# Attention block on eight cores: heads 0 and 1 projected together by block of x, value pairs ahead of the moves

## The chip, the cores and the metric

The kernel runs on all 8 cores of one Trainium2 chip, two dies of four cores (0 to 3 and 4 to 7). The 16 images are shared out, two to a core, and every core runs the same program on its own data. The metric is the device time in microseconds of the slowest core.

## The reference

```python
N_HEADS = 8
B, C, H, W = x.shape                 # 16, 512, 32, 32
S, d_k = H * W, C // N_HEADS         # 1024, 64
xr = x.reshape(B, C, S).transpose(0, 2, 1)
qkv = (xr @ w_qkv + b_qkv).reshape(B, S, N_HEADS, 3 * d_k)
q, k, v = jnp.split(qkv, 3, axis=-1)
attn = jnp.einsum('bihd,bjhd->bijh', q, k) * d_k ** -0.5
attn = jax.nn.softmax(attn, axis=2)
out = jnp.einsum('bijh,bjhd->bihd', attn, v).reshape(B, S, C)
out = out @ w_proj + b_proj
return out.transpose(0, 2, 1).reshape(B, C, H, W) + x
```

All arrays are float32; w_qkv is 512 x 1536, w_proj 512 x 512.

## The kernel before

**Splitting.** TensorE works on the fp32r type. To keep float32's accuracy each operand is held as a high part (a ScalarE copy into fp32r) and a low part (the difference from the original, by VectorE or GpSimd), and a product is the sum of high x high, high x low and low x high. With the 512 channels in KT = 4 blocks of 128, one projection into one PSUM bank is NT = 12 matmuls, in the order of TERMS: for each block k the terms (0,0), (0,1), (1,0), where the first digit is the weights' part and the second that of x.

**Tiling.** x of one image lies in xs[0] and xs[1] (high and low) as 4 blocks of 128 channels by 1024 positions, each in two halves of 512 (NH = 2, called n). For a head, project_qk gives q and k (128 rows) of one half of the positions, 12 matmuls of 512 columns. project_v gives the values of two tiles of 128 positions for four heads ("value pair"), 24 matmuls of 256 columns; four value pairs (V0 = 4) cover an image for heads 0 to 3. ScalarE copies a bank with the bias into qk_h or v_hl (qk_high, v_high), VectorE forms the low part from the same bank (qk_low, v_low), and only then is the bank free. SyncE then moves the head's rows by five DMAs (move_head) into k1, q1, k2, where they have the layout that the scores need.

**Two stages.** A start-up stage, written out by hand for each engine, goes up to the loop over units: 64 units (8 heads x 8 tiles) per image, where unit U computes two 128 x 512 score blocks (L641, L643), their exponentials (L832, L835), their low parts on GpSimd (L1102), and the weighted values of the unit before (L559, L561); between them stand matmuls of the next heads' projections (L512) and values (L528), and the row maxima of a head six units ahead (first_scores L539, maximum L921). The maxima are moved by DMA into row 0 of q2 (move_max, L313), so that the scores come out less their maximum. Before the loop the six first maxima (MAX0 = 6) must be there; four of them (EARLY = 4) come from early_scores (L569, L571), which reads copies of head 0 made by VectorE (L959, L960) and needs no moves. The other two come from first_scores and need the moves.

**Order around the change.** Every engine has its own queue and the order in it is that of the code; semaphores join them.
- TensorE: 18 warm-up matmuls; head 0 by block k and half n into the banks ps_o and acc; head 1's first half into ps_g; early_scores 0 and 1; head 1's second half into st[2]; early_scores 2 and 3; value pairs 0 and 1 into ps_o and acc, each when the low part of the bank's head-0 half is done (l_done); then the wait for the moves (moved[0]); first_scores 4, value pair 2 into ps_g (wait for l_done 3), first_scores 5, value pair 3 into ps_o; waits for l_done 4 and max_done 6; the loop.
- ScalarE: high parts of w0 and x, w_high_v(0), both qk_high of head 0, then weights 1, 2 and 3, each behind its DMA; then the wait for moved[0]; both qk_high of head 1; v_high 0 to 3; the loop.
- VectorE: low parts of weights and of x's first half; the copies for early_scores; qk_low of head 0; maxima 0 to 3; qk_low of head 1; v_low 0 to 3, with maximum 4 behind v_low 0 and maximum 5 behind v_low 1; the loop.
- GpSimd: three memsets, the low parts of x's second half (L1080), the low parts of the value weights 0 and 1 (L1085), row 0 of k2 (which gives "ready"), the low parts of q/k weights 1 to 3 (L1072); the loop.
- SyncE issues every DMA: w0 in halves (L342) with the eight x chunks (L347), all biases of q and k (L371, "bqk", 1024 elements of four bytes), w1, w2, and, behind the low parts of x's first half, w3; then, behind l_done 2, the five moves of head 0 (L306); then four move_max; the loop. In the loop's unit 0 it moves head 1, in unit 1 it loads the value biases and those of the output.

The weights w1 to w3 are 768 KB each (two heads' q, k, v columns), a move is 256 KB.

Of the kernel before, what the change touches and what calls it, by code (L numbers as in the profile page):

```python
# [5 lines left out]
def attention_kernel(nc, x, w_qkv, b_qkv, w_proj, b_proj, out):  # L6
# [116 lines left out]
    with ctx:  # L123
# [84 lines left out]
        v_banks = [ps_o, acc, ps_g, ps_o]  # L208
# [19 lines left out]
        x_low_first = [sem(f"x_low_first{n}") for n in range(NH)]  # L228
        k_copied = sem("k_copied")
# [70 lines left out]
        def _(sp):  # L300
# [70 lines left out]
            sp.dma_start(bqk[:], bq[0:P, :], allow_slow_non_contiguous=True).then_inc(bqk_loaded, 16)  # L371
            for j in (1, 2):
                load_w(j, ALL_K, w_loaded[j])

            sp.wait_ge(x_low_first[0], KT)
            load_w(3, ALL_K, w_loaded[3])

            sp.wait_ge(l_done, 2)
            move_head(0)
# [5 lines left out]
            def body(B):  # L385
                b, at = B.b, B.at
                for U in range(UNITS):
# [21 lines left out]
                    if U == 1 and B.first:  # L409
                        bvv = b_qkv.rearrange("(k a c) -> a c k", a=2, c=3 * D)  # L410
# [97 lines left out]
        def _(pe):  # L508
# [69 lines left out]
            for k in range(KT):  # L578
                for n in range(NH):
                    for e in range(k * NT // KT, (k + 1) * NT // KT):  # L580
                        _, i, j = TERMS[e]
                        if i:
                            pe.wait_ge(wqk_low[0], k // HALF_K + 1)
                        elif j:
# [5 lines left out]
                    if k == KT - 1:  # L590
                        mm.then_inc(qk_done, 1)

            project_qk(qk_banks[2], 0, 1, 0, range(NT)).then_inc(qk_done, 1)
# [5 lines left out]
            project_qk(qk_banks[3], 0, 1, 1, range(NT)).then_inc(qk_done, 1)  # L599
# [3 lines left out]

            for j in range(2):
                pe.wait_ge(wv_low[j], 1)
            for pair in range(2):
                pe.wait_ge(l_done, pair + 1)
                first_v(pair)
            pe.wait_ge(moved[0], 16 * MOVES)
            for it in range(EARLY, MAX0):  # L610
                pe.wait_ge(max_done, it - 1)
                first_scores(0, it, s1_banks[it % 2]).then_inc(s1_done, 1)
                if it == EARLY:
                    pe.wait_ge(l_done, 3)
                else:
                    pe.wait_ge(vl_done, 1)
                first_v(it - 2)
# [131 lines left out]
        def _(act):  # L749
# [52 lines left out]
            for j in (2, 3):  # L802
                act.wait_ge(w_loaded[j], 16)
                w_high_qk(j, ALL_K)
                w_high_v(j)

            act.wait_ge(moved[0], 16 * MOVES)
            act.wait_ge(s1_done, EARLY)
            for n in range(NH):
                act.wait_ge(qk_done, n + 3)  # L810
                qk_high(1, n, qk_banks[n + 2])
            for i in range(V0):
                act.wait_ge(v_done, i + 1)
                v_high(i, v_banks[i])

# [3 lines left out]
            def body(B):  # L819
                b, at = B.b, B.at  # L820
                for U in range(UNITS):
# [15 lines left out]
                    if kind == "qk" and e == span - 1:  # L837
                        head, n = divmod(i, 2)
# [58 lines left out]
        def _(dve):  # L897
# [66 lines left out]
            for it in range(EARLY):  # L964
                dve.wait_ge(s1_done, it + 1)
                maximum(it, s1_banks[it % 2])
# [183 lines left out]
```

## Time and profile before

| | us |
|---|---|
| median of 3 runs | 513.88 (513.83 to 515.83) |
| the profiled execution | 514.57 |
| its span on the slowest core (core 1) | 512.7 |
| spans of the eight cores | 508.4 to 512.7 |
| TensorE busy | 496.0 |
| VectorE, ScalarE, GpSimd busy | 431.2, 374.4, 372.7 |

The times of rows are microseconds from the start of the core's span; "DVE" is VectorE, "ACT" ScalarE, "POOL" GpSimd, "PE" TensorE's matmuls, "PEld" its weight loads, and "SPq" a DMA issue on SyncE. In a timeline a row gives start, duration, engine, line, operation, output<-inputs, shape, count, and in brackets how long the engine sat idle before it and what released it. Matmuls are pipelined: their starts are issues, and the written duration is longer than the distance to the next one. "Granted clock" is what the throttle gave TensorE as a share of full speed; it was between 0.997 and 1.000 on the eight cores.

### The profile page before, as it was taken

The page shows a single profiled execution, that of the slowest core. Times are in us where ns is not written, and L with a number is a line of the kernel's source. Part 1 is how long each engine was busy: PE and PEld are TensorE (multiplying, and loading weights), DVE is VectorE, ACT ScalarE, POOL GpSimd, SP SyncE. Part 2 cuts the span into 40 slices and gives each one's busy share as a digit, 9 for nine tenths or more (in the row PEclk, how much of TensorE's full clock was granted, in tenths as well). Part 3 has the DMA queues.
Part 4 walks back from the last instruction along what each step waited for, and adds up shares of the span by engine and source line. Part 5 has one row for each costly group of instructions (what it writes and reads, how often), then busy time and mean ns, then how long its engine had stood idle before and what let it go on. Part 6 is the DMA issues. An engine that isn't in the chain of part 4 may idle for free.

```text
span 512.7 us, 7658 instructions; the slowest of 8 cores (508.4 to 512.7 us)
## 1 busy us (share of the span) xinstructions
PE 496.0 (97%) x2322; PEld 400.7 (78%) x2322; DVE 431.2 (84%) x579; ACT 374.4 (73%) x702; POOL 372.7 (73%) x294
## 2 busy tenths in 40 slices
PE   6989999999999998999999999999999999999995
PEld 5687867888888776888888888888888888777773
DVE  2648998989899989989889978888987989999724
ACT  4537877788787888887878667687776878888820
POOL 4737786879767899888677866778666887799821
PEclk9999999999999999999999999999999999999999
DMA  8956581505150384606156451625234251832125
GB/s 222 254 117 196 183 201 24 123 13 126 20 125 21 89 136 106 126 13 145 37 119 172 121 141 46 151 54 124 64 92 115 52 131 37 167 112 56 50 54 174
DMA packets 48745, 55.18 MB, mean 108 GB/s; under 512 B 29024, under 2 KB 31072, under 8 KB 48448
## 3 DMA queue, kind: packets, MB, share of 16 engines
q1 hardware_dynamic: 48704, 54.69, 43.4%
q8 instruction: 19, 0.31, 0.3%
q14 instruction: 22, 0.18, 0.1%
HBM read 21.05 MB, written 8.52 MB: 58 GB/s over the span
## 4 chain that ended last, share of the span: by engine, by line
PE 76%; DVE 7%; DMA 7%; issue 5%; ACT 2%; SPq 1%; POOL 1%; POOLq 0%; DVEq 0%; ACTq 0%
PE ps_g L512 17%; PE ps_o L559 10%; PE st_all L641 9%; PE s L539 9%; PE st_all L643 9%; PE ps_o L561 9%; PE ps_g L528 7%; DVE acc L918 3%; DMA s<-sum_d 2%; DMA rinv<-x_in 2%; DMA k<-qk_l 2%; PE st_all L545 1%; PE st_all L546 1%; DVE nm L921 1%; DMA sum_d<-rinv 1%
## 5 line engine op out<-in xcount | busy, mean ns | idle before, releaser
L1102 POOL TENSOR_TENSOR p_hl<-p,p_hl 128x512 fp32r<-128x512 f32 x256 | 327.0, 1301 | 107.3 <-ACT p_hl L835 107.2
L832 ACT ACTIVATE p<-st_all 128x512 f32<-128x512 f32 x256 | 154.1, 602 | 80.6 <-PE st_all L643 67.9
L921 DVE TENSOR_REDUCE nm<-s 128x1 fp32r<-128x1024 f32 x125 | 152.2, 1218 | 28.3 <-PE s L539 26.1
L918 DVE TENSOR_TENSOR acc<-acc,p 128x512 f32<-128x512 f32 x224 | 155.0, 692 | 9.3 <-ACT p_hl L835 2.0
L835 ACT ACTIVATE p_hl<-st_all 128x512 fp32r<-128x512 f32 x256 | 154.9, 605 | 0.0
L559 PE MATMUL ps_o<-p_hl,v_hl 128*128 128x512 f32 x256 | 100.9, 394 | 1.1 <-POOL p_hl L1102 1.0
L641 PE MATMUL st_all<-q,k 128*128 128x512 f32 x256 | 100.0, 391 | 0.1
L561 PE MATMUL ps_o<-p_hl,v_hl 128*128 128x512 f32 x256 | 100.1, 391 | 0.0
L643 PE MATMUL st_all<-q,k 128*128 128x512 f32 x256 | 99.9, 390 | 0.0
L539 PE MATMUL s<-k,q 128*128 128x512 f32 x246 | 77.0, 394 | 3.2 <-DVE nm L921 2.2
L559 PEld LDWEIGHTS ps_o<-p_hl,v_hl 128*128 128x128 f32 x256 | 48.1, 188 | 17.6 <-POOL p_hl L1102 3.6
L539 PEld LDWEIGHTS s<-k,q 128*128 128x128 f32 x246 | 44.8, 188 | 15.0 <-DVE nm L921 4.7
L641 PEld LDWEIGHTS st_all<-q,k 128*128 128x128 f32 x256 | 48.1, 188 | 10.5 <-issue 0.5
L643 PEld LDWEIGHTS st_all<-q,k 128*128 128x128 f32 x256 | 48.1, 188 | 9.9
L561 PEld LDWEIGHTS ps_o<-p_hl,v_hl 128*128 128x128 f32 x256 | 48.1, 188 | 9.4
L512 PE MATMUL ps_g<-x_h,wq_pair 128*128 128x512 f32 x136 | 46.9, 389 | 0.0
L1066 POOL TENSOR_TENSOR o<-tmp,rinv 128x512 f32<-128x512 f32 x16 | 22.1, 1380 | 11.5 <-DMA rinv<-rinv_d 11.5
L528 PE MATMUL ps_g<-wv,x_h 128*128 128x256 f32 x144 | 29.0, 283 | 1.2 <-DVE qk_l L899 0.8
L512 PEld LDWEIGHTS ps_g<-x_h,wq_pair 128*128 128x128 f32 x136 | 25.5, 188 | 5.3
L899 DVE SCALAR_TENSOR_TENSOR qk_l<-ps_g,bqk,qk_h 128x512 fp32r<-128x512 f32 x29 | 21.6, 746 | 7.5 <-ACT qk_h L751 7.5
L512 PE MATMUL ps_g<-x_l,wq_pair 128*128 128x512 f32 x68 | 26.5, 389 | 0.0
L528 PEld LDWEIGHTS ps_g<-wv,x_h 128*128 128x128 f32 x144 | 23.6, 190 | 2.7 <-DVE qk_l L899 1.2
(154 smaller groups left out, 648.1 us busy)
## 6 DMA issues: line engine op xcount, KB each, us to landing
k<-qk_h SPq DMA_DIRECT2D x32, 256.0 KB, 4.3
ring_all<-x_in SPq DMA_DIRECT2D x16, 256.0 KB, 4.3
q<-qk_h SPq DMA_DIRECT2D x16, 256.0 KB, 3.8
q<-qk_l SPq DMA_DIRECT2D x16, 256.0 KB, 4.9
k<-qk_l SPq DMA_DIRECT2D x16, 256.0 KB, 5.0
rinv<-rinv_d SPq DMA_DIRECT2D x32, 128.0 KB, 3.0
q<-q SPq DMA_DIRECT2D x31, 128.0 KB, 5.0
wq_pair<-wq_d SPq DMA_DIRECT2D x6, 512.0 KB, 4.8
```

The costliest lines, as they stand in the source:

```text
L512: mm = nc.tensor.matmul(bank, left(i, k), right(j, k), start=e == 0, stop=e == NT - 1)
L528: mm = nc.tensor.matmul(bank[:, tile * 4 * D:(tile + 1) * 4 * D], xs[j][:, k, at:at + P], weights[:, i, k, :], start=e == 0, stop=e == NT - 1)
L539: mm = nc.tensor.matmul(bank[:, cols(n)], q1[head % 2][:, it * P:(it + 1) * P], k1[head % 2][:, cols(n)], start=True, stop=True)
L559: nc.tensor.matmul(ps_o[:], values, p_h[:, slot, :], start=pair == 0 and e == 0, stop=False)
L561: mm = nc.tensor.matmul(ps_o[:], values, p_l[:, slot, :], start=False, stop=pair == 3 and e == 1)
L641: nc.tensor.matmul(st[slot % RING][:], k1[i][:, keys], q1[i][:, cols(n)], start=True, stop=False)
L643: nc.tensor.matmul(st[slot % RING][:], k2[i][:, keys], q2[:, cols(n)], start=False, stop=True).then_inc(st_done, 1)
L832: nc.scalar.activation(p[:, to, :], st[slot % RING][:], ACT.Exp, scale=SCALE)
L835: nc.scalar.activation(p_h[:, to, :], st[slot % RING][:], ACT.Exp, scale=SCALE).then_inc(st_free, 1)
L918: nc.vector.tensor_tensor(acc[:], acc[:], probs, ALU.add).then_inc(acc_done, 1)
L921: nc.vector.tensor_reduce(nm[:, it:it + 1], bank, AXX, ALU.max, negate=True).then_inc(max_done, 1)
L1102: nc.gpsimd.tensor_tensor(p_l[:, to, :], p[:, to, :], p_h[:, to, :].bitcast(f32), ALU.subtract).then_inc(pl_done, 1)
```

## The change

The start-up stage is reordered; the loop is the same but for one DMA and its wait.
- TensorE: in the loop over blocks k, the three matmuls of each half of head 1 follow those of head 0, so four banks are filled at once. Early scores 0 and 1, value pair 0 into ps_o, early scores 2 and 3, value pair 1 into acc, pair 2 into ps_o, pair 3 into acc, each behind the low part of the bank's last content; then the wait for the moves, and first_scores 4 and 5.
- ScalarE: the wait for the moves and head 1's two copies stand ahead of v_high(3) instead of v_high(0); the high parts of weights 3 come behind v_high(3).
- VectorE: two maxima, v_low(0), two maxima, v_low(1), v_low(2), head 1's low parts, v_low(3), maxima 4 and 5. It also takes the last low part of x's second half from GpSimd (semaphore x_low_end).
- SyncE: the moves of head 0 are issued before w3. Only heads 0 and 1 of the q/k biases (256 elements) are loaded at the start, the rest in unit 1 of the loop, and ScalarE waits for them ahead of head 2's copy.

```diff
-        v_banks = [ps_o, acc, ps_g, ps_o]
+        v_banks = [ps_o, acc, ps_o, acc]
@@ SyncE
-            sp.dma_start(bqk[:], bq[0:P, :], allow_slow_non_contiguous=True).then_inc(bqk_loaded, 16)
+            sp.dma_start(bqk[:, 0:2], bq[0:P, 0:2], allow_slow_non_contiguous=True).then_inc(bqk_loaded, 16)
             for j in (1, 2):
                 load_w(j, ALL_K, w_loaded[j])
 
+            sp.wait_ge(l_done, 2)
+            move_head(0)
             sp.wait_ge(x_low_first[0], KT)
             load_w(3, ALL_K, w_loaded[3])
-
-            sp.wait_ge(l_done, 2)
-            move_head(0)
             sp.wait_ge(ready, 1)
...
                     if U == 1 and B.first:
+                        sp.dma_start(bqk[:, 2:HEADS], bq[0:P, 2:HEADS], allow_slow_non_contiguous=True
+                                     ).then_inc(bqk_loaded, 16)
@@ TensorE
                         if i:
                             pe.wait_ge(wqk_low[0], k // HALF_K + 1)
+                        elif j and k == KT - 1 and n == 1:
+                            pe.wait_ge(x_low_end, 1)
                         elif j:
                             pe.wait_ge(x_low_first[n], k + 1)
...
-            project_qk(qk_banks[2], 0, 1, 0, range(NT)).then_inc(qk_done, 1)
+                for n in range(NH):
+                    mm = project_qk(qk_banks[2 + n], 0, 1, n, range(k * NT // KT, (k + 1) * NT // KT))
+                    if k == KT - 1:
+                        mm.then_inc(qk_done, 1)
+
             pe.wait_ge(k_copied, 1)
             pe.wait_ge(q_copied, 1)
             pe.wait_ge(h_done, NH)
             early_scores(0)
             early_scores(1)
-            project_qk(qk_banks[3], 0, 1, 1, range(NT)).then_inc(qk_done, 1)
+            for j in range(2):
+                pe.wait_ge(wv_low[j], 1)
+            pe.wait_ge(l_done, 1)
+            first_v(0)
             for it in range(2, EARLY):
                 pe.wait_ge(max_done, it - 1)
                 early_scores(it)
-
-            for j in range(2):
-                pe.wait_ge(wv_low[j], 1)
-            for pair in range(2):
-                pe.wait_ge(l_done, pair + 1)
+            pe.wait_ge(l_done, 2)
+            first_v(1)
+            for pair in range(2, V0):
+                pe.wait_ge(vl_done, pair - 1)
                 first_v(pair)
             pe.wait_ge(moved[0], 16 * MOVES)
             for it in range(EARLY, MAX0):
                 pe.wait_ge(max_done, it - 1)
                 first_scores(0, it, s1_banks[it % 2]).then_inc(s1_done, 1)
-                if it == EARLY:
-                    pe.wait_ge(l_done, 3)
-                else:
-                    pe.wait_ge(vl_done, 1)
-                first_v(it - 2)
@@ ScalarE
-            for j in (2, 3):
-                act.wait_ge(w_loaded[j], 16)
-                w_high_qk(j, ALL_K)
-                w_high_v(j)
-
-            act.wait_ge(moved[0], 16 * MOVES)
-            act.wait_ge(s1_done, EARLY)
-            for n in range(NH):
-                act.wait_ge(qk_done, n + 3)
-                qk_high(1, n, qk_banks[n + 2])
+            act.wait_ge(w_loaded[2], 16)
+            w_high_qk(2, ALL_K)
+            w_high_v(2)
+
             for i in range(V0):
+                if i == V0 - 1:
+                    act.wait_ge(moved[0], 16 * MOVES)
+                    act.wait_ge(s1_done, EARLY)
+                    for n in range(NH):
+                        act.wait_ge(qk_done, n + 3)
+                        qk_high(1, n, qk_banks[n + 2])
                 act.wait_ge(v_done, i + 1)
                 v_high(i, v_banks[i])
+            act.wait_ge(w_loaded[3], 16)
+            w_high_qk(3, ALL_K)
+            w_high_v(3)
...
+                        if B.first and i == 4:
+                            act.wait_ge(bqk_loaded, 32)
@@ VectorE
+            k = KT - 1
+            dve.wait_ge(x_high, 2 * k + 2)
+            nc.vector.tensor_tensor(xs[1][:, k, cols(1)], x_stage[k + KT], xs[0][:, k, cols(1)].bitcast(f32),
+                                    ALU.subtract).then_inc(x_low_end, 1)
...
-            for it in range(EARLY):
+            for it in range(2):
                 dve.wait_ge(s1_done, it + 1)
                 maximum(it, s1_banks[it % 2])
-            for n in range(NH):
-                dve.wait_ge(h_done, n + 3)
-                qk_low(1, n, qk_banks[n + 2])
             for i in range(V0):
+                if i == V0 - 1:
+                    for n in range(NH):
+                        dve.wait_ge(h_done, n + 3)
+                        qk_low(1, n, qk_banks[n + 2])
                 dve.wait_ge(vh_done, i + 1)
                 v_low(i, v_banks[i])
-                if EARLY + i < MAX0:
-                    dve.wait_ge(s1_done, EARLY + i + 1)
-                    maximum(EARLY + i, s1_banks[i % 2])
+                if i == 0:
+                    for it in range(2, EARLY):
+                        dve.wait_ge(s1_done, it + 1)
+                        maximum(it, s1_banks[it % 2])
+            for it in range(EARLY, MAX0):
+                dve.wait_ge(s1_done, it + 1)
+                maximum(it, s1_banks[it % 2])
@@ GpSimd
-            for k in range(KT):
+            for k in range(KT - 1):
                 pool.wait_ge(x_high, 2 * k + 2)
```

## Rows read from the trace of the kernel before

**Rows 1.** The page, part 1: busy us (share of the span) xinstructions.
```profile
PE 496.0 (97%) x2322; PEld 400.7 (78%) x2322; DVE 431.2 (84%) x579; ACT 374.4 (73%) x702; POOL 372.7 (73%) x294
```

**Rows 2.** Timeline of core 1, TensorE, projection of head 0 and start of head 1.
```profile
10.86 0.63 PE L512 MATMUL acc<-x_h,wq_pair 128*128 128x512 f32 x1
...
11.29 0.51 PE L512 MATMUL ps_o<-x_h,wq_pair 128*128 128x512 f32 x1
...
11.64 0.40 PE L512 MATMUL ps_o<-x_l,wq_pair 128*128 128x512 f32 x1
...
16.61 0.40 PE L512 MATMUL acc<-x_h,wq_pair 128*128 128x512 f32 x1
...
16.84 0.40 PE L512 MATMUL ps_g<-x_h,wq_pair 128*128 128x512 f32 x1
```

**Rows 3.** Timeline of core 1, what follows head 0's last matmul.
```profile
17.05 0.69 ACT L751 ACTIVATE qk_h<-acc,bqk 128x512 fp32r<-128x512 f32 x1 [0.27 <-PE acc L512]
...
19.38 0.63 ACT L784 ACTIVATE wv<-o 128x512 fp32r<-128x512 f32 x1 [1.65 <-DMA o<-w_qkv_in]
...
19.70 0.49 PE L569 MATMUL s<-q,qk_h 64*128 64x512 f32 x1
...
20.09 1.29 POOL L1085 TENSOR_TENSOR wv<-o,wv 128x512 fp32r<-128x512 f32 x1 [2.63 <-ACT wv L784]
...
20.36 0.50 PE L512 MATMUL st_all<-x_h,wq_pair 128*128 128x512 f32 x1
```

**Rows 4.** Timeline of core 1: head 1's first copy, value pair 2's first and last matmul.
```profile
30.94 0.69 ACT L751 ACTIVATE qk_h<-ps_g,bqk 128x512 fp32r<-128x512 f32 x1 [3.13 <-DMA k<-qk_l]
...
32.46 0.38 PE L528 MATMUL ps_g<-wv,x_h 128*128 128x256 f32 x1 [0.78 <-DVE qk_l L899]
...
35.32 0.28 PE L528 MATMUL ps_g<-wv,x_h 128*128 128x256 f32 x1
```

**Rows 5.** Chain of waits of core 1 up to 60 us: start us, us, what.
```profile
22.82 8.09 DMA k<-qk_l
```

**Rows 6.** The page, part 6: a move's median time to landing in us.
```profile
k<-qk_l SPq DMA_DIRECT2D x16, 256.0 KB, 5.0
```

**Rows 7.** Timeline of core 1, GpSimd, low part of q/k weights 3.
```profile
27.84 2.38 POOL L1072 TENSOR_TENSOR os_hl<-ring_all,os_hl 128x1024 fp32r<-128x1024 f32 x1
```

**Rows 8.** Timeline of core 1, end of value pair 3 and start of the loop.
```profile
38.64 0.28 PE L528 MATMUL ps_o<-wv,x_h 128*128 128x256 f32 x1
...
38.76 0.40 PE L641 MATMUL st_all<-q,k 128*128 128x512 f32 x1
...
38.96 0.60 ACT L755 ACTIVATE v_hl<-ps_o 128x512 fp32r<-128x512 f32 x1 [2.73 <-PE ps_o L528]
...
39.59 0.69 DVE L906 TENSOR_TENSOR v_hl<-ps_o,v_hl 128x512 fp32r<-128x512 f32 x1 [1.67 <-ACT v_hl L755]
...
40.42 1.23 DVE L921 TENSOR_REDUCE nm<-s 128x1 fp32r<-128x1024 f32 x1
...
41.70 0.73 PE L539 MATMUL s<-k,q 128*128 128x512 f32 x2 [0.31 <-DVE nm L921]
```

**Rows 9.** DMA issues in the first 60 us: count, KB each, us to landing.
```profile
q<-nm SPq DMA_DIRECT2D x12, 0.5 KB, 3.3
...
bqk<-b_qkv_in SPq DMA_DIRECT2D x1, 4.0 KB, 8.9
```

**Rows 10.** Timeline of core 1, move of maximum 7 and unit 4's first score matmul.
```profile
44.25 0.54 SPq L313 DMA_DIRECT2D q<-nm  x1
...
51.09 0.39 PE L641 MATMUL st_all<-q,k 128*128 128x512 f32 x1
```

**Rows 11.** Timeline of core 7, TensorE: sixteenth matmul of the projection, start of the loop.
```profile
15.05 0.40 PE L512 MATMUL acc<-x_h,wq_pair 128*128 128x512 f32 x1
...
38.02 0.40 PE L641 MATMUL st_all<-q,k 128*128 128x512 f32 x1
```

More of the change, by code:

```diff
@@ L228, in attention_kernel @@
         x_low_first = [sem(f"x_low_first{n}") for n in range(NH)]
+        x_low_end = sem("x_low_end")
         k_copied = sem("k_copied")
```

## The prediction

> **What bounds the kernel now.** I read the page first. TensorE is busy for 97% of the span [rows 1]: in the loop over units it hardly stops, so an edit that leaves the loop alone can only move the point where the loop begins, and the rest follows at the same distance. The diff touches only what lies ahead of the loop, and one DMA at its second unit. So I ask when the loop's first score matmul (L641) issues: 38.76 us on core 1, the slowest core, directly behind the last matmul of the fourth value pair [rows 8].
>
> The second view is core 1's timeline up to there. TensorE projects head 0 up to 16.61 us, with waits for x, then from 16.84 on half of head 1 [rows 2]. The third is the chain of waits: the moves of head 0, the last issued at 22.82 us, land 8.09 us later [rows 5], and ScalarE takes head 1's banks only at 30.94 [rows 4]. TensorE stands still on both sides of that point, about 1 us each (its first matmul afterwards, 32.46, waited 0.78 us and the weight load longer [rows 4]), because the third value pair needs a bank that head 1 holds. From 11.64 to 16.61 us it issued 16 matmuls, 3.7 us at the 0.23 us of a full issue rate, so 1.3 us of waits for x. Together that is some 3.3 us of idle TensorE, all the change can win. Last I looked at the other cores, since the time is that of the slowest of eight.
>
> **Part 1: heads 0 and 1 by block of x.** 48 matmuls are now issued in the order of x's arrival, 12 per block, where 24 of head 0 came first. Nothing is added, but head 0's last result comes later: ahead of the end of its second half stand 42 matmuls instead of 24. An issue takes 0.43 us early on (10.86 to 11.29) and 0.23 us later (16.61 to 16.84) [rows 2]. 512 columns in these times are the 1.2 and the 2.4 GHz level, although the granted clock reads full. On core 1 the eighth matmul issues at 11.64 us; 34 more at 0.23 put the 42nd at 19.46, against 16.61 for the 24th now. The waits for x are filled with head 1: the low parts of x are there before their turn. The last one moved from GpSimd to VectorE is therefore priced at zero; without this cover it could win or lose no more than the 0.4 us in which the second half of head 0 now trails.
>
> What hangs on head 0: ScalarE's copy starts 0.44 us behind the issue (17.05 after 16.61) and takes 0.69; only then, in ScalarE's order, comes the high part of value weights 1 (it waited for its DMA at 19.38 so far), and 0.71 us later GpSimd's low part, 1.29 us [rows 3]. 19.46 + 0.44 + 0.69 + 0.71 + 1.29 = 22.6 us, which is when the first value pair can begin. TensorE has ended head 1 at 20.9 and the first two early scores (0.66 us from 19.70 to 20.36 [rows 3]) at 21.8, so this new wait costs 0.8 us; it is the one added here, and early scores 2 and 3 and all value pairs are queued behind it. The copies to q2 and q1 and the low parts of VectorE end about 2.75 us later than before (22.4 instead of 19.6), and with them SyncE's moves.
>
> **Part 2: four value pairs in two banks ahead of the moves.** Each pair spans 2.86 us from first to last issue (32.46 to 35.32 [rows 4]). Pairs 0 and 1 are parted by early scores 2 and 3 (0.66 plus a 0.3 us change), the others by 0.12. Banks: pair 2 needs the low part of pair 0, ready near 27.2 us, pair 3 that of pair 1, near 31; both are earlier than TensorE comes to them (29.5 and 32.5), so the cost is nothing. Should VectorE's two maxima ahead of pair 1's low part slip by 1.4 us, it would show. Sum: 22.65 + 4 x 2.86 + 0.96 + 0.24 = 35.3 us for the last value matmul. Now it is 38.64 [rows 8]: 3.3 us gained, just the idle time above.
>
> But the tail is new. Maxima 4 and 5 used to run between value pairs and were over while TensorE worked on pair 3. Now VectorE does them behind the low part of pair 3, and the loop still waits for all six maxima. From rows: last value matmul to ScalarE's copy 0.32 (38.64 to 38.96), to VectorE's low part 0.63 (39.59), this 0.69, one maximum 1.23, and 1.28 from the start of the other to the TensorE matmul it frees (40.42 to 41.70) [rows 8]: 4.15 us, in which TensorE has only 0.9 us of scores. 35.3 + 4.15 = 39.4 us. On core 1 the loop starts 0.7 us later than at 38.76. The loop's own fill is not shortened by a freer VectorE: its first maximum waited for TensorE's scores there, not for VectorE.
>
> **Part 3: the last weights behind the moves.** The moves no longer stand behind w3. Issued from 22.4 us, with 8.09 us as the upper price [rows 5] for the last of them issued at about 25.6, they land by 33.7 us; the second bound, 5.0 us (the median landing of the page [rows 6]), gives 30.6. ScalarE asks for them at 33.2, behind pair 2's copy, and TensorE at 35.4. I take 31, nearer the second, as w3 is out of the way. Saved: the whole wait, but it is already counted in the 3.3 us. w3 itself is issued at some 26.5 us; on ScalarE its two copies come behind pair 3's, in the tail: even at GpSimd's 2.38 us for the whole they end at 38.7, before the loop's first exponential at 40. GpSimd's low part of it (2.38 us [rows 7]) ends near 39. Cost zero, covered by VectorE's tail; without the tail about 1 us.
>
> **Part 4: first biases alone.** 256 instead of 1024 four-byte elements are loaded at the start. The 4 KB took 8.9 us to land [rows 9], behind x; w1 and w2 come earlier by up to 2 us, which nobody waits for now. The other 768 go to SyncE's queue at unit 1: 0.6 us of issue, and they stand before maximum 7's move, issued at 44.25, whose reader is unit 4's scores at 51.09 [rows 10]. The moves of head 1 shift by 2.2 us as well (35.3 for 33.09). Maximum 7's move would be issued at about 45.3, land after the median 3.3 us of these moves [rows 9] and up to 2 us of bias elements: 50.6 against 51.8 for its reader. Nothing, with 1.2 us of cover.
>
> **The other cores.** When TensorE goes from 0.43 to 0.23 us differs: near 11.3 us on core 1, but on core 7 only at its 16th matmul, 15.05 us [rows 11]; cores 4 and 6 show the same late change. Before, this was hidden, since x and the moves set the pace. Now core 7's 42nd matmul is at 15.05 + 26 x 0.23 = 21.0 us, and with the same 19.9 us behind it the loop starts at 41.0 instead of 38.02 [rows 11]: 3.0 us later. Its span becomes 512.3 + 3.0 = 515.3 us, core 1's 512.7 + 0.7 = 513.4. The slowest core is 2.6 us slower; about 0.3 us comes off, because engines begin their next instruction a little before the written end of the one before (I summed durations). So +2.3 us.
>
> **The rivals.**
> - All cores speed up early, as core 1 did, since TensorE's work is denser. Against it: the first eight matmuls keep their gaps, and cores 4, 6 and 7 were dense and still late. The loop starts at 39.4 us on core 7 too, 1.3 us later than now: 512.3 + 1.3 = 513.6 us of span, 0.9 over core 1's now, a median of 514.8.
> - Slower, by the clock: TensorE now rests about 3 us just before the loop, longer than any rest at full speed in this stretch. If it falls to 0.43 us per issue for the loop's first 15 matmuls or so, as core 7's first 15 were, that is 15 x 0.2 = 3 us, partly hidden by the loop's fill of 5 us, so 1.5 to 3 us on top of the forecast's 516.2: 518.5. It decides once the rest is long enough for the clock to fall. Against it: the two rests near 31 us, with one issue pair between them, did not lower it (the value matmuls behind them keep their pace [rows 4]).
> - Slower, by the biases: if maximum 7's move lands as the 4 KB of biases did, 8.9 us after its issue, it comes at 54.2, 2.4 us after its reader: 516.2 + 2.4 = 518.6.
> - Moves or tail are cheaper than I count, by 3 us in all, so that the gain of part 2 stands: 516.2 - 3.0 = 513.2, a little faster. A gain over 0.5% would need a loop start before 36.5 us on every core, below the 35.3 + 0.9 plus any tail.
>
> The Trainium skill, TensorE: Matmul & The Clock Gate, Part 1, says that the array's clock is gated to half while the engine has been idle and opened after sustained work, at a point that varies between runs. By that rule the second rival's fall is possible and the first rival's uniform early change is not; no row here shows a fall from full speed after a rest.
>
> **How the numbers follow.** The profiled execution took 514.57 us with a span of 512.7, and the median of the runs is 513.88, so 0.69 less. 514.57 + 2.3 = 516.9 profiled, and 516.2 as a median. Chances: forecast 0.50, early speed-up 0.22, clock fall 0.12, biases 0.08, shorter chain 0.08 (0.05 of it a real gain). 0.5%, about what a measurement of this kernel can tell, is 2.6 us: above 516.45 lie nearly half of the forecast's own chance and both slow rivals, 0.42; faster 0.05; the rest, 0.53, within. The range 513.5 to 518.6 takes in all five but their ends; the forecast's own is 515.0 to 517.5.
>
> **What would show it.** In the changed kernel's timeline: head 0's second copy on ScalarE near 19.9 us on an early core and 21.5 on a late one; the first value matmul just behind GpSimd's low part at 22.6; no wait for moves on ScalarE; the last value matmul near 35.3; a rest of TensorE of about 3 us released by VectorE's maximum; the loop at 39.4 to 41. It would be wrong if TensorE's wait ahead of the loop were missing, if matmuls in it were at 0.43 us, if unit 4 waited for a DMA, or if the loop's units took another time than the 3.6 us they take now.

## The result, and the profile after

The changed kernel is slower by a factor of 1.0043 [1.0028, 1.0058]: on the 514.64 us median of the 19 runs of the kernel before that ran beside it, +2.2 us (+1.4 to +3.0). On the 513.88 us of the prediction that is 516.1 us, where 516.2 was forecast. The loss is just below the prediction's bound of 0.5%, and the interval reaches across that bound: that the kernel is slower is clear of noise, that it is slower by a size that counts is not. (The ratios leave out runs in which some cores held a lower mean granted clock, ten of the changed kernel's 19 at 0.90 to 0.95, which make its plain median 532.15 us, and where such cores are in a trace below, the others are read.) The profiled execution took 516.34 us, its span 514.2 on the slowest core, now core 3 (before 514.57 and 512.7).

The size came out. Some of the steps behind it did not, as the rows show. The engines' busy times are those of [rows 1] within 1.5 us, but for 2.2 us more of weight loads, which overlap; so the loss isn't work. The page, part 1, changed kernel:

```profile
PE 496.6 (97%) x2322; PEld 402.9 (78%) x2322; DVE 431.4 (84%) x580; ACT 374.1 (73%) x702; POOL 371.2 (72%) x293
```

Timeline of core 3: where TensorE's matmuls go from 0.43 to 0.23 us apart, what hangs on head 0's last matmul (the 42nd), and the first value pair:

```profile
13.80 0.59 PE L514 MATMUL st_all<-x_h,wq_pair 128*128 128x512 f32 x1
14.22 0.40 PE L514 MATMUL ps_o<-x_h,wq_pair 128*128 128x512 f32 x1
14.46 0.39 PE L514 MATMUL ps_o<-x_l,wq_pair 128*128 128x512 f32 x1
...
20.83 0.39 PE L514 MATMUL acc<-x_h,wq_pair 128*128 128x512 f32 x1
...
21.26 0.69 ACT L755 ACTIVATE qk_h<-acc,bqk 128x512 fp32r<-128x512 f32 x1
...
21.84 0.62 ACT L788 ACTIVATE wv<-o 128x512 fp32r<-128x512 f32 x1
...
22.54 1.29 POOL L1103 TENSOR_TENSOR wv<-o,wv 128x512 fp32r<-128x512 f32 x1 [5.66 <-ACT wv L788]
...
23.93 0.36 PE L530 MATMUL ps_o<-wv,x_h 128*128 128x256 f32 x1 [0.69 <-POOL wv L1103]
```

This is the new wait of part 1, and its releaser is the one that the prediction named. Next, on the same core, the last move of head 0, ScalarE's copy of head 1 that needs it (on the other seven cores it starts 0.49 us behind the start of the value copy before it, here 0.69, though the brackets show no idle time), and the new tail, from the last value matmul to the loop's first score matmul:

```profile
26.75 0.58 SPq L307 DMA_DIRECT2D k<-qk_l  x1
...
33.70 0.60 ACT L759 ACTIVATE v_hl<-ps_o 128x512 fp32r<-128x512 f32 x1 [2.28 <-PE ps_o L530]
34.39 0.69 ACT L755 ACTIVATE qk_h<-ps_g,bqk 128x512 fp32r<-128x512 f32 x1
...
36.26 0.28 PE L530 MATMUL acc<-wv,x_h 128*128 128x256 f32 x1
...
36.58 0.60 ACT L759 ACTIVATE v_hl<-acc 128x512 fp32r<-128x512 f32 x1 [0.92 <-PE acc L530]
...
37.21 0.69 DVE L915 TENSOR_TENSOR v_hl<-acc,v_hl 128x512 fp32r<-128x512 f32 x1 [0.68 <-ACT v_hl L759]
...
37.82 1.22 DVE L930 TENSOR_REDUCE nm<-s 128x1 fp32r<-128x1024 f32 x1
...
38.95 1.22 DVE L930 TENSOR_REDUCE nm<-st_all 128x1 fp32r<-128x1024 f32 x1
...
40.27 0.47 PE L645 MATMUL st_all<-q,k 128*128 128x512 f32 x1 [2.79 <-DVE nm L930]
```

Where [rows 8] has 0.12 us between the last value matmul and the loop, there are now 4.01: one copy, one low part and two maxima in a row, while TensorE rests for 2.79. What the rest does to the clock stands in the granted clock of the stretches (window, its length, busy time of PE, PEld, DVE, ACT, POOL with instructions, granted clock, DMA share, GB/s; core 3):

```profile
36.00:40.00 4.00, 1.48 (x9) 0.95 (x7) 3.32 (x4) 2.06 (x3) 1.80 (x1) 1.00 0.59 145
40.00:41.00 1.00, 0.73 (x3) 0.67 (x4) 0.17 (x1) 0.00 (x0) 0.55 (x1) 1.00 0.87 221
41.00:44.00 3.00, 3.00 (x9) 2.17 (x9) 1.79 (x2) 2.91 (x7) 1.75 (x2) 0.59 1.01 214
44.00:46.00 2.00, 2.00 (x8) 1.56 (x7) 1.29 (x3) 1.12 (x3) 2.00 (x3) 0.77 0.20 2
46.00:48.00 2.00, 2.00 (x11) 1.65 (x10) 1.90 (x3) 1.72 (x4) 1.82 (x3) 1.00 0.26 2
```

On core 3 the clock is full during the rest and for about a microsecond behind it, then falls to the 1.2 GHz level (0.50 in each full microsecond) until about 44.5 us. The chain of waits has the same in single steps: a score matmul every 0.43 us, where it is 0.23 us at full clock (start us, us, what):

```profile
42.11 0.43 PE st_all L645
42.53 0.43 PE st_all L647
42.96 0.43 PE st_all L645
```

All eight cores of this execution show the fall, beginning 0.4 to 1.4 us behind the loop's start. Over the eight, before and after, in us from the span's start, each point read from a core's timeline:

| mean of 8 cores (latest) | before | after | change |
|---|---|---|---|
| last value matmul | 37.65 | 35.56 | -2.09 |
| from there to the loop | 0.12 | 4.00 | +3.88 |
| loop's first score matmul | 37.77 (38.76) | 39.56 (40.27) | +1.79 |
| from there to unit 2 | 5.06 | 5.38 | +0.32 |
| unit 2's first score matmul | 42.83 (43.83) | 44.94 (45.63) | +2.11 |
| from there to the end | 468.04 | 467.66 | -0.4 |

The 2.2 us of the runs is made ahead of unit 2: 2.1 us won, 3.9 given back in the tail, 0.3 by the clock. The last row says that on the mean of the cores the rest of the program takes the same time within 0.4 us. For a single core it says less: from unit 2 to the end it is 466.1 to 469.4 us before and 466.2 to 468.6 after. Core 1, for one, starts the loop 0.8 us later than before and ends 1.6 us earlier (511.1 us for 512.7). The slowest core reaches unit 2 1.8 us later than the slowest before.

### The profile page after: what moved, and what is told of

Same layout as the page of the kernel before. It is cut to its first block, busy times and chain, and to the rows that moved or that the text cites. A ratio compares the mean times of both kernels' runs of the same rounds, so it can differ in the third digit from the quotient of the medians.

```text
span 514.2 us, 7659 instructions; the slowest of 8 cores (511.1 to 514.2 us)
## 1 busy us (share of the span) xinstructions
PE 496.6 (97%) x2322; PEld 402.9 (78%) x2322; DVE 431.4 (84%) x580; ACT 374.1 (73%) x702; POOL 371.2 (72%) x293
## 4 chain that ended last, share of the span: by engine, by line
PE 79%; DVE 7%; DMA 5%; issue 5%; ACT 2%; POOL 1%; POOLq 0%; DVEq 0%; SPq 0%; ACTq 0%
PE ps_g L514 17%; PE st_all L645 10%; PE st_all L647 10%; PE ps_o L561 10%; PE s L541 10%; PE ps_o L563 9%; PE ps_g L530 7%; DVE acc L927 3%; DMA s<-sum_d 1%; PE st_all L547 1%; DVE nm L930 1%; DMA ring_all<-x_in 1%; PE st_all L548 1%; PE ps_o L530 1%; PE acc L530 1%
## 5 line engine op out<-in xcount | busy, mean ns | idle before, releaser
L1120 POOL TENSOR_TENSOR p_hl<-p,p_hl 128x512 fp32r<-128x512 f32 x256 | 327.0, 1300 | 98.8 <-ACT p_hl L842 98.5
L530 PE MATMUL ps_g<-wv,x_h 128*128 128x256 f32 x128 | 25.9, 283 | 0.4 <-DVE x_l L1025 0.4
L937 DVE TENSOR_TENSOR tmp<-ps_o,tmp 64x512 f32<-64x512 f32 x32 | 21.9, 685 | 1.5 <-ACT tmp L767 1.0
```

The lines of the kernel that those rows point to most:

```text
L530: mm = nc.tensor.matmul(bank[:, tile * 4 * D:(tile + 1) * 4 * D], xs[j][:, k, at:at + P], weights[:, i, k, :], start=e == 0, stop=e == NT - 1)
L1120: nc.gpsimd.tensor_tensor(p_l[:, to, :], p[:, to, :], p_h[:, to, :].bitcast(f32), ALU.subtract).then_inc(pl_done, 1)
```

## The experiments

Ratios are to the kernel before, with their 95% intervals. The first four change one thing each in the changed kernel. Loop starts and other points of time are those of the one profiled execution of each kernel.

**The tail.** Maxima 4 and 5 over 128 of 1024 columns, in the same place.

```diff
             for it in range(EARLY, MAX0):
                 dve.wait_ge(s1_done, it + 1)
-                maximum(it, s1_banks[it % 2])
+                maximum(it, s1_banks[it % 2][:, 0:P])
```

> The changed kernel, but maxima 4 and 5 of head 0 are taken over 128 of the 1024 columns only (a part of the computation is left out). Theory (the new tail sets the loop's start: last value matmul, ScalarE, VectorE's low part, two maxima of 1.22 us, loop): each maximum takes about 0.25 us instead of 1.22, the loop starts 1.9 us earlier (4.0 us behind the last value matmul becomes 2.1), and the time falls from 516.9 to about 515.0 us. Rival (TensorE's own scores or the loop's fill set the pace, the maxima are beside the path): no change, 516.9.

0.9998 [0.9980, 1.0016]: the whole loss is gone. Timeline of core 1 of this kernel:

```profile
37.71 0.28 DVE L930 TENSOR_REDUCE nm<-s 128x1 fp32r<-128x128 f32 x1
37.91 0.28 DVE L930 TENSOR_REDUCE nm<-st_all 128x1 fp32r<-128x128 f32 x1
38.09 2.40 POOL L1090 TENSOR_TENSOR os_hl<-ring_all,os_hl 128x1024 fp32r<-128x1024 f32 x1 [7.86 <-ACT os_hl L784]
...
38.29 0.47 PE L645 MATMUL st_all<-q,k 128*128 128x512 f32 x1 [0.93 <-issue]
...
40.45 1.28 POOL L1120 TENSOR_TENSOR p_hl<-p,p_hl 128x512 fp32r<-128x512 f32 x1
```

The tail is 2.14 us, the loop starts at 37.76 on the mean, the granted clock stays 1.00 on all cores. The stretch from the loop's start to unit 2 is 5.30 us all the same, not 5.06: GpSimd's low part of w3 now holds up the first low part of the loop (L1120), which follows it at 40.45 (2.16 us behind the loop's start, 1.92 before). That is the cost of part 3 that the tail had covered, 0.2 us, where the prediction had "without the tail about 1 us".

**The clock.** The rest ahead of the loop filled with twelve matmuls into a free bank, whose result nobody reads.

```diff
             pe.wait_ge(l_done, QK0)
+            for _ in range(12):
+                nc.tensor.matmul(ps_g[:], xs[0][:, 0, 0:P], xs[0][:, 0, cols(0)], start=True, stop=True)
             pe.wait_ge(max_done, MAX0)
```

> The changed kernel with 12 matmuls without use (512 columns, into a bank that is free) in TensorE's rest before the loop, 2.8 us of the 3.2. Theory (the fall of the granted clock to 0.50 from 41.2 to 44.5 us comes from this rest, and costs only 0.3 us because the loop's fill hides it): the clock stays at 1.00 over the loop's start, unit 2 begins 5.07 us behind the loop's start and not 5.36, time 516.6. Rival (the lower clock costs its full price, 14 issues at 0.2 us more): unit 2 and the time are 2 to 3 us earlier, 514. Second rival (the rest is not the cause): clock and time stay.

1.0038 [1.0018, 1.0059]. Timeline and windows of core 4 of this kernel:

```profile
36.92 2.88 PE L625 MATMUL ps_g<-x_h 128*128 128x512 f32 x12
```

```profile
41.00:44.00 3.00, 2.68 (x11) 1.40 (x9) 2.18 (x3) 3.00 (x7) 2.16 (x2) 1.00 0.89 163
```

The clock is full where it was 0.59, and the stretch up to unit 2 is 5.15 to 5.17 us on the eight cores instead of 5.36 to 5.47. So without the rest there is no fall, and the fall costs 0.2 to 0.3 us, not the 1.5 to 3 of the prediction's rival: the slow matmuls lie in the loop's fill, where TensorE had time to spare. The time is that of the changed kernel within the interval, as so small a part must be. The rest alone does not settle whether the clock falls, however. In other runs TensorE rested for the same 2.79 us and the clock stayed full on some cores, as on core 0 of the kernel with the memsets late (further down), timeline and window:

```profile
38.84 0.47 PE L645 MATMUL st_all<-q,k 128*128 128x512 f32 x1 [2.79 <-DVE nm L930]
```

```profile
40.00:43.00 3.00, 2.69 (x11) 1.39 (x9) 2.20 (x3) 3.00 (x7) 2.17 (x2) 1.00 0.90 163
```

There it fell on four cores of eight, and with the heads apart (next) on six. The cores with the full clock reach unit 2 in 5.13 to 5.14 us, the four that fell beside them in 5.37, the same price again.

**Part 1 undone.** Head 1 again behind head 0, the rest of the change kept.

```diff
-                for n in range(NH):
-                    mm = project_qk(qk_banks[2 + n], 0, 1, n, range(k * NT // KT, (k + 1) * NT // KT))
-                    if k == KT - 1:
-                        mm.then_inc(qk_done, 1)
+            for n in range(NH):
+                project_qk(qk_banks[2 + n], 0, 1, n, range(NT)).then_inc(qk_done, 1)
```

> The changed kernel with heads 0 and 1 one after the other again: head 0 by block of x, then head 1, both ahead of the early scores; all else as in the change. Theory (filling the waits for x wins up to 1.3 us of TensorE on cores whose clock rises early and nothing on late ones, but makes the first value pair wait 0.8 to 1.1 us for head 0's copies): the two cancel, the first value matmul is within 0.5 us of where it is now (22.3 to 23.9), on late cores earlier, and the time is 516.4 to 517. Rival (the interleaving is worth its waits for x, 1.3 us): 518.2.

1.0047 [1.0027, 1.0066]. The first value matmul came at 22.0 to 23.5 us on seven cores (25.5 on core 4, whose matmuls went to 0.23 us only at 19.05). From the last projection's matmul to the first value matmul it is 0.98 to 0.99 us instead of 1.74, but that last matmul issues later: at 21.06 to 22.52 us on the seven cores (mean 21.77), against a mean of 21.50 over the eight in the changed kernel. What the order by block wins in the projection, it pays back at wv: the loop starts at 39.46 on the mean of the eight here (39.11 without core 4), and at 39.56 there. No gain from it can be seen, in the time either.

**Part 3 undone.** w3 ahead of the moves, the rest of the change kept (in `SyncE`, the two lines of w3 again ahead of `sp.wait_ge(l_done, 2)` and `move_head(0)`).

> The changed kernel with w3 loaded ahead of head 0's moves again. Theory (the moves have left the path: on seven cores they land near 31 us and ScalarE asks for them at 32.6 to 34.1): w3's 768 KB are through before the moves are issued at 23 to 24 us or delay them by under 2 us; loop start and time stay, 516.9 within 0.3. Rival (the order of these DMAs is what keeps the moves off the path): they land 2.6 us later, the loop too, 518.5 to 519.5.

1.0042 [1.0024, 1.0060], loops from 38.58 to 40.53 (mean 39.55). With four value pairs ahead of the moves, the order of the DMAs is off the path.

**Part 3 alone, in the kernel before.** ScalarE takes w3 up between value pairs 1 and 2.

```diff
@@ SyncE
-            sp.wait_ge(x_low_first[0], KT)
-            load_w(3, ALL_K, w_loaded[3])
             sp.wait_ge(l_done, 2)
             move_head(0)
+            sp.wait_ge(x_low_first[0], KT)
+            load_w(3, ALL_K, w_loaded[3])
@@ ScalarE
-            for j in (2, 3):
-                act.wait_ge(w_loaded[j], 16)
-                w_high_qk(j, ALL_K)
-                w_high_v(j)
+            act.wait_ge(w_loaded[2], 16)
+            w_high_qk(2, ALL_K)
+            w_high_v(2)
...
             for i in range(V0):
+                if i == 2:
+                    act.wait_ge(w_loaded[3], 16)
+                    w_high_qk(3, ALL_K)
+                    w_high_v(3)
```

> One part alone, on the kernel before: w3 is loaded behind head 0's moves, and ScalarE takes its high parts between value pairs 1 and 2; projection, banks and maxima are as before. Theory (before, the moves were late because they stood behind w3, and TensorE stood still for them for up to 2 us; nothing else of the change is needed to win that): head 0's moves, issued from 19.7 us, land by 28 us instead of 29 to 31; the loop starts at 36.8 to 37.2 us on every core (37.2 to 38.8 before), the time falls by 0.7 to 1.9 us, ratio 0.997 to 0.9985. Rival (the moves are slow by themselves, or ScalarE's w3 copies delay the value pairs): ratio 1.000 or above.

0.9977 [0.9959, 0.9995]: 1.2 us faster than the kernel before (0.3 to 2.1). Loops start at 36.68 to 37.31 us (mean 36.94, before 37.77). Timeline of core 7 of this kernel, whose counterparts are [rows 4, 5]:

```profile
22.92 0.58 SPq L306 DMA_DIRECT2D k<-qk_l  x1
23.55 1.28 SPq L342 DMA_DIRECT2D ring_all<-w_qkv_in  x1
...
29.03 0.69 ACT L750 ACTIVATE qk_h<-ps_g,bqk 128x512 fp32r<-128x512 f32 x1 [7.22 <-DMA k<-qk_l]
```

The move lands 6.1 us after its issue, at 29.0 and not by 28 as expected, and its reader starts at 28.9 to 29.5 us on the eight cores, 29.4 to 30.9 before. The same edit is worth nothing that shows in the changed kernel (1.0043 with it, 1.0042 without) and 1.2 us here, because only here does anything wait for the moves.

**Part 4 alone, in the kernel before** (`bqk[:, 0:2]` at the start, `bqk[:, 2:HEADS]` at unit 1, ScalarE's wait at head 2), and **part 4 on top of part 3**.

> Another part alone, on the kernel before: 256 q/k bias elements at the start, the other 768 in unit 1. Theory (the 768 elements cost the DMA engines up to 2 us near 13 us; the moves that stand behind w1, w2 and w3 land about 1 us earlier, and unit 4 is not reached by the later load): loop starts 0.3 to 1 us earlier on the cores that start late, ratio 0.998 to 0.9995. Rival (the later load delays the move of maximum 7, unit 4 waits): ratio above 1.001.

> Both DMA parts without the rest: the kernel before with w3 behind the moves and the first biases alone. Theory (the bias part wins nothing by itself, ratio 1.000 alone, and the moves now wait for head 0's low part and not for the queue ahead): the same as w3 late alone, 0.9977; loop starts within 0.3 us of it. Rival (the moves stand behind the biases and w2, and gain again): loop starts 0.5 us earlier, 0.9965.

1.0000 [0.9984, 1.0015] alone; 0.9982 [0.9962, 1.0002] with part 3, the same as part 3 without it. No gain or loss of the split shows in the time. In the profiled execution of the split alone the loops did start at 37.07 us on the mean, 0.7 us before those of the kernel before, as expected; with part 3 they started at 37.51, 0.6 later than without. The one execution of each doesn't tell this from chance.

**ScalarE's order.** In the changed kernel, w_high_v(1) ahead of head 0's two copies, so that GpSimd's low part of it is early.

```diff
             w_high_v(0)
+            act.wait_ge(w_loaded[1], 16)
+            w_high_v(1)
             act.wait_ge(bqk_loaded, 16)
             for n in range(NH):
                 act.wait_ge(qk_done, n + 1)
                 qk_high(0, n, qk_banks[n])
-            act.wait_ge(w_loaded[1], 16)
-            w_high_v(1)
@@ GpSimd
+            pool.wait_ge(x_low_first[1], KT - 1)
             for i in range(2):
                 mm = nc.gpsimd.memset(k2[i][0:1, :].bitcast(f32), 1.0)
```

The added wait of GpSimd is for work of its own that stands ahead of it.

> The changed kernel, but ScalarE takes the high part of value weights 1 ahead of head 0's copies (and GpSimd has a wait for its own earlier work, which costs nothing). Theory (the first value pair waits for head 0's copies by this weight only): GpSimd's low part ends near 20 us, the first value matmul comes 0.7 us earlier behind the last matmul of head 1 (now 1.74 us behind it), and so does the loop; time 516.2, ratio about 1.0030. Rival (the low part of head 0, needed for the bank, comes at the same time as the weight): no change, 1.0043.

1.0043 [1.0021, 1.0065], no gain. On cores 0 to 3 the gap between the last projection and the first value matmul was 2.31, 1.30, 2.16 and 1.90 us (1.74 in the changed kernel). GpSimd, free earlier, runs its memsets just where VectorE copies head 0. Timeline of core 0 of this kernel:

```profile
20.16 2.12 POOL L1107 MEMSET k<- 1x1024 f32 x2
20.42 0.97 DVE L972 CAST q<-qk_h 64x512 fp32r<-64x512 f32 x1 [4.60 <-ACT qk_h L755]
21.42 1.14 DVE L973 CAST q<-qk_h 64x512 fp32r<-64x512 f32 x1
```

The same copies take 0.42 us each in the changed kernel (21.44 on core 3). To test this, the memsets were put behind both copies, on top of the edits above:

```diff
             pool.wait_ge(x_low_first[1], KT - 1)
+            pool.wait_ge(k_copied, 1)
             for i in range(2):
                 mm = nc.gpsimd.memset(k2[i][0:1, :].bitcast(f32), 1.0)
```

> The changed kernel with value weights 1 ahead of head 0's copies, as tried before, and GpSimd's two memsets of k2's row held back until VectorE's copies for the early scores are done. Theory (in the earlier try GpSimd's memsets ran beside VectorE's copies and stretched them from 0.42 us to up to 1.14 us each, so head 0's low part came late and gave the gain back): both copies take 0.42 us, the first value matmul is about 1.2 us behind the last matmul of head 1 on every core (1.3 to 2.3 in the earlier try, 1.74 in the changed kernel), the loop starts 0.5 us earlier than in the changed kernel for the same clock. Rival (the copies are slow for another reason): copies above 0.6 us on some cores.

Timeline of core 0 of this kernel:

```profile
20.72 0.42 DVE L972 CAST q<-qk_h 64x512 fp32r<-64x512 f32 x1 [4.34 <-ACT qk_h L755]
21.17 0.42 DVE L973 CAST q<-qk_h 64x512 fp32r<-64x512 f32 x1
...
21.72 1.83 POOL L1108 MEMSET k<- 1x1024 f32 x2 [1.38 <-DVE q L973]
```

Both copies take 0.42 us on every core, the gap is 1.05 to 1.06 us on all eight, the loop starts at 38.89 on the mean (39.56), and the ratio is 1.0016 [0.9999, 1.0034]. So it was the memsets beside them that stretched the copies; the two memsets took 1.83 us here, 2.12 beside the copies. The Trainium skill, SBUF — State Buffer, section Who interferes with whom, says that a VectorE copy can use a second pair of ports, the only one that GpSimd has, and that whoever holds it keeps it for its whole instruction. By that rule each copy would end just behind one of the two memsets; by an estimate that takes each as half of the 2.12 us, they end at 21.22 and 22.28, and the copies at 21.39 and 22.56, so the trace agrees.

**The tail's banks.** In the changed kernel, first_scores 4 and 5 change banks, so that maximum 4 is of st, which the loop's first unit needs, and the loop waits for five maxima instead of six.

```diff
-                pe.wait_ge(max_done, it - 1)
-                first_scores(0, it, s1_banks[it % 2]).then_inc(s1_done, 1)
+                pe.wait_ge(max_done, EARLY)
+                first_scores(0, it, s1_banks[(it + 1) % 2]).then_inc(s1_done, 1)
             pe.wait_ge(l_done, QK0)
-            pe.wait_ge(max_done, MAX0)
+            pe.wait_ge(max_done, MAX0 - 1)
@@ VectorE
-                maximum(it, s1_banks[it % 2])
+                maximum(it, s1_banks[(it + 1) % 2])
```

> The changed kernel with the banks of scores 4 and 5 exchanged, so that the last maximum reads the bank that the loop's unit 0 does not need for its first scores, and the loop waits for five maxima instead of six. Theory (the tail of 4.0 us sets the loop's start): one maximum of 1.2 us leaves the path, the loop starts 2.8 us behind the last value matmul, the clock does not fall any more on most cores, time 515.3, ratio 1.001 to 1.002. Rival (the gain is given back, since the sixth maximum is needed by the first scores at unit 0's end): 1.0043.

1.0001 [0.9983, 1.0018]. The tail is 2.87 us instead of 4.0, the rest in it 1.66 instead of 2.79. The clock stayed full on six cores, where unit 2 follows the loop's start by 5.13 us, and fell to half on cores 3 and 4 (5.55). The shorter tail gives back 1.1 us and the clock 0.1; that the time comes back by 2.2 lies within the intervals, and unit 2 still starts at 43.92 on the mean (42.83 before, 44.94 in the changed kernel).

**The early clock.** Warm-up matmuls of 512 instead of 128 columns (their operand acc_h set by a VectorE memset ahead of them), in the changed kernel and in the kernel before with part 3.

```diff
-                nc.tensor.matmul(ps_g[:, 0:P], ones[:], ones[:], start=True, stop=True)
+                nc.tensor.matmul(ps_g[:], ones[:], acc_h[:], start=True, stop=True)
```

> The changed kernel with its 18 warm-up matmuls 512 columns wide instead of 128, so that TensorE is at work until x arrives near 8 us. Theory (on cores where TensorE goes from 0.43 to 0.23 us per issue late, at 13 to 14.2 us, up to 2 us are lost, since the 42 matmuls ahead of head 0's end now set the pace): issues are 0.23 us apart from the first or soon after, the loop starts at 38 to 38.7 us on all cores (38.65 to 40.27 now), ratio about 1.001 to 1.002. Rival (x and its low parts set the pace as soon as TensorE is faster, or the clock's rise does not depend on this work): loop starts as now, 1.0043.

> The kernel before with w3 behind the moves (as measured alone, ratio 0.9977) and with the wide warm-up matmuls, a version meant to beat both kernels. Theory (with the moves out of the way, TensorE's late clock is next on some cores): issues at 0.23 us from 8.5 us on, but x still arrives until 14.5 us, so head 0 ends 0.2 to 1 us earlier only where the clock was late; loop starts 36.3 to 37.0, ratio 0.9965 to 0.998. Rival (x sets the pace entirely): 0.9977.

Timeline of core 3 of the first: the projection's matmuls are 0.23 us apart from the first one on, where the changed kernel had 0.43 up to 14.22.

```profile
8.49 0.40 PE L514 MATMUL ps_o<-x_h,wq_pair 128*128 128x512 f32 x1
8.72 0.40 PE L514 MATMUL ps_o<-x_l,wq_pair 128*128 128x512 f32 x1
8.96 0.40 PE L514 MATMUL ps_o<-x_h,wq_pair 128*128 128x512 f32 x1
```

The change from 0.43 to 0.23 us came by 8.5 to 9.6 us on all cores, and on cores 0 to 3, 6 and 7 the loop began at 37.9 to 38.6 us, 1.0 us or more ahead of the changed kernel's mean. The time, 1.0037 [1.0008, 1.0066] from three runs, is too wide to tell this from nothing. In the kernel before with part 3 it brought 0.9987 [0.9964, 1.0010] and loops at 37.1 to 37.6, no earlier than without (36.7 to 37.3): there x and the moves set the pace, as the prediction had it. Both are open in time. The edit also changes more than the width: the narrow warm-up ends at 5.2 us and TensorE then rests 2.6 to 3.6 us until the projection, the wide one lasts nearly up to it. Which of the two raises the clock was not taken apart.

## Why the prediction came out, and where it did not

- **What bounds the kernel.** Held on the mean of the cores: only the start of the loop moved, and the rest followed at the same distance (468.04 and 467.66 us). Carried over to single cores, as the prediction does for cores 1 and 7, it did not hold: 513.4 and 515.3 us of span were forecast for them, 511.1 and 513.1 measured.
- **Part 1.** Held in mechanism and price: the chain of copy, copy and low part up to the first value matmul took 3.10 us from the 42nd matmul (forecast 3.1), the wait was released by GpSimd, 0.69 us (0.8). TensorE's matmuls up to 22.19 follow at 0.23 us with no wait for x_low_end, priced at zero.
- **Part 2.** Held in mechanism: TensorE's rest in the tail is released by the maximum, the tail is 4.0 us against 4.15, and shortening it gives the whole loss back. The rival of a shorter chain falls with it. On core 1, 35.3 us was forecast for the last value matmul and 35.58 measured, 39.4 for the loop and 39.58 measured, but this nearness is luck. The 42nd matmul was forecast there at 19.46 and issued at 20.17, since the matmuls went to 0.23 us only at 13.3 and not near 11.3; the four value pairs took 12.3 us against 12.6, and with the tail and what leads up to the pairs that gave back 0.6.
- **Part 3.** "Nearer the second" bound was wrong for the slowest core: the last move landed at 34.37 us, 7.6 us after its issue, against an upper price of 8.09, on the others 5.0 to 6.0. The cover of 2 us was gone there: ScalarE waited for it, 0.2 us, where the prediction had no wait. Nothing that follows came later for it (the value pairs took 12.33 us, 12.30 to 12.33 on the others). On the other cores the move landed about 1 us or more ahead of its reader. w3's own cost without the tail is 0.2 us, not 1.
- **Part 4.** Held; unit 4 starts 3.62 us after unit 3, as every unit does. The rival with biases that land late is refuted: the move of maximum 7 was issued at 46.67 us on core 3 (forecast 45.3) and took 2.4 to land, 3.8 ahead of unit 4's scores, and on no core did it land later than 50.5. Its premise fails too. DMA issues in the first 60 us, changed kernel, against [rows 9]:

```profile
bqk<-b_qkv_in SPq DMA_DIRECT2D x1, 1.0 KB, 8.6
bqk<-b_qkv_in SPq DMA_DIRECT2D x1, 3.0 KB, 3.1
```

A quarter of the elements took 8.6 us in the old place, so nearly all of the 8.9 was the place in the queue behind x, not the elements.

- **The other cores: the first step that failed.** The prediction took core 7's late clock from [rows 11] as it stood, 21.0 us for the 42nd matmul, and added 19.9 us. The change from 0.43 to 0.23 us came at 11.8 to 14.2 us on the eight cores, on core 7 at 13.4 and last on core 3, which had changed at 12.1 before: a late clock is not a core's own. The rival that all change early, as core 1 did, holds for two cores. The slowest core's 42nd matmul issued at 20.83. What follows it measured 3.10 + 12.33 + 4.01 = 19.44 us; the prediction writes 19.9 and adds 20.0 (41.0 less 21.0), so the 0.3 us taken off for overlap was needed, and nearly 0.3 more. The latest loop start was 40.27, not 41.0 less 0.3.
- **The clock: the second.** It was given 0.12, with "the two rests near 31 us ... did not lower it" against it. Those rests are about 1 us each and say nothing about 2.79. It fell on all eight cores, and matmuls of the loop at 0.43 us were on the prediction's own list of signs that it is wrong. The price failed too: of 15 matmuls times 0.2 us the prediction took at most half as hidden by the loop's fill, and nearly all of it is; 0.2 to 0.3 us is left.

The two misses lie on either side of the sum: a latest loop start 0.4 us earlier than forecast, and 0.3 us of clock that was not in it. That the forecast's 2.3 us stands so near the measured 2.2 owes something to this. It also owes something to which core is the slowest, since a core's span is not set by its loop start alone.

## What to carry to other kernels

Moving work ahead of a wait wins that wait's time only if nothing that used to run beside the moved work is left behind it: here a copy, a low part and two maxima that had cost nothing beside TensorE's work became 4 us of tail for 2.1 us won. A reordering is best taken apart on the chip, since one of its parts (last weights behind the moves) was worth 1.2 us alone and nothing that shows in company. And a fallen clock is to be priced by what TensorE has to do in that stretch, not by its matmuls times the difference.

## What the runs showed of the hardware

- A rest of 2.79 us at full clock (core 3, up to 40.27) was followed by a fall to the 1.2 GHz level 0.4 to 1.4 us after TensorE had resumed, on eight cores of eight. The same rest was followed by a fall on six of eight with the heads apart, and on four of eight with the memsets late; a rest of 1.66 us on two of eight, one of 0.93 us on none, and none fell where the rest was filled. The Trainium skill, TensorE: Matmul & The Clock Gate, Part 1, has the clock gated to half by recent inactivity, at a point that varies; the trace agrees, down to the cores that differ.
- With eighteen warm-up matmuls of 128 columns up to 5.2 us and a rest of 2.6 to 3.6 us behind them, the projection's matmuls were 0.43 us apart, the 1.2 GHz level, until 11.8 to 14.2 us, although the granted clock reads 1.00 there. With the same number of 512 columns they were 0.23 us apart by 8.5 to 9.6 us in one kernel and by 9.1 to 10.1 in the other, where core 6, after a rest of 1.75 us, fell again for about 3 us.
- VectorE's copy of 64 x 512 went from 0.42 to 0.97 and 1.14 us beside two GpSimd memsets of a single partition, and the memsets from 1.83 to 2.12 us.
